# A two-block recommender on 8 cores: first norm moved into its own half and copied by ScalarE, end layers and scores by passes of 64 users

## The chip, the cores and the metric

The kernel runs on the 8 NeuronCores of one Trainium2 chip. Each core serves 256 of the 2048 users with the same program and all weights; the cores don't exchange anything. The metric is device microseconds of the slowest core, as the median of several executions.

## What is computed

Each user has 64 item ids. Ids are gathered from a table of 25,001 rows of 64 values, a position is added, and the padding id is masked. Two blocks of attention and feed-forward follow, then a last norm of the last token only, and the product with 25,000 output embeddings:

```python
mask = (input_ids != NUM_ITEMS)[..., None]
seq = (item_emb[input_ids] + pos_emb[None]) * mask
for i in range(2):                                  # NBLOCKS
    q = layernorm(seq, ln1_g[i], ln1_b[i])
    x = mha(q, seq, Wq[i], bq[i], Wk[i], bk[i], Wv[i], bv[i])   # one head, causal, key and query masks
    x = layernorm(x + q, ln2_g[i], ln2_b[i])
    x = relu(x @ W1[i] + b1[i]) @ W2[i] + b2[i] + x
    seq = x * mask
y = layernorm(seq, lnf_g, lnf_b)[:, -1, :] @ out_item_emb.T     # (users, 25000), float32
```

The output is 25.6 MB a core, the output table 6.4 MB.

## The kernel before

The 256 users of a core are 4 passes of 64 users. A pass has 4 lanes u of 16 users; a lane's 1024 tokens are 8 tiles of 128 tokens x 64 values, side by side in a 128x512 tile. Two lanes make a group g (0 or 1), so that there are eight groups (g, n) of 16 gathered tiles, in the order (0,0), (1,0), (0,1) ... (1,3).

GpSimd gathers tile after tile (line 1080) and adds position and mask (1088, 1090), with four gathers in flight. The other engines run the same list of 13 calls, `all_halves` (lines 1044 to 1058), each in its own version, `half_pe`, `half_act` and `half_dve`; every engine executes its instructions in the order written, and semaphores hold the engines together (`Steps` gives each step's count). I number the calls 0 to 12. A half may hold several parts, whose instructions are interleaved by hand:

- `zero=(g, n)`: statistics of a group's tokens on VectorE (`token_stats`, line 839), and their chain of 13 small instructions (`norm_step`, 775 to 811) that ends in the reciprocal root. The chain runs over `zero` and `second` at once.
- `first=(g, n)`: at the start of the half VectorE centres (819) and scales (823) the group's tokens; TensorE turns tokens and normalized tokens (`turn`, 429), ScalarE evicts them (712, 722); then the G product (608), values (617), sums (625) and scores (637), softmax on VectorE (861 to 891) and ScalarE (751).
- `second=(g, n)`: the rest of the first block for a group: attention product (572), residual (851), second norm (844, 853, 858), W1 (674), W2 (681), the next layer's input (894) and its turn (686).
- `rows=n` and `done=n`: the second block for the last tokens of pass n alone: norm, scores (660, 669, 670) and exponential (768) in `rows`; the attention product (561), A2 (913, 915) and x2 (947) in `done`.
- `end=c`: the end layers and last norm of a block c of 128 users (two passes): `end_dve`, `end_pe`, `end_act` (lines 431 to 498). Step b is a norm, yT, h, o the feed-forward, z the residual, c the last norm, fin the scale and `hid` the copy into the left operand of the scores.
- `table`: rounds of turning the output table into `embT` (296, 305), in halves 0 to 4.

Scores are cut into 100 items, 50 slices of 500 columns for each of the two blocks of 128 users. `multiply` (line 513) makes one matmul of an item: 64 rows of `embT` (even or odd items lie in the two row halves of TensorE) against 128 users. `leave` (524, 526) copies the bank into every other column of an output buffer, and SyncE stores a pair of items as 128 rows of 4,000 B (1067), from seven buffers in turn. Six PSUM banks take part; four of them serve the lanes until half 9. `slices` says at which points of halves 9 to 12 which items are placed; the rest, 50 items of the second block, comes after half 12, where ScalarE and VectorE evict in turn. The first block's end layers are in half 9, the second's in half 12.

## Time and profile before

| | us |
|---|---|
| median of 3 runs (lowest, highest) | 443.67 (442.26, 444.21) |
| the profiled execution | 441.46 |
| its span on the slowest core, core 6 | 439.7 |
| spans of the 8 cores | 437.7 to 439.7 |
| TensorE busy, share of the span | 291.9, 66% |
| VectorE busy | 256.6, 58% |
| GpSimd busy | 229.4, 52% |
| ScalarE busy | 166.0, 38% |

All numbers of the trace are of core 6. Times in it run from the first instruction. A busy share is a mean over stages with different limits: until about 269 us GpSimd gathers, from about 350 us the output is stored, and the two stretches hardly meet.

### The profile page before, as it was taken

To read this page: it belongs to the slowest core of one execution; us is meant where nothing else is said; L and a number is where in the kernel's file an instruction comes from. 1 tells how busy PE (TensorE), PEld (TensorE's weight loads), DVE (VectorE), ACT (ScalarE), POOL (GpSimd) and SP (SyncE) were. 2 spreads that over 40 slices of the span, in tenths; PEclk is the share of its full clock that TensorE was granted. 3 is DMA by queue.
4 is the path that set the end of the run, shared out by engine and by line. 5 is a ranking of instruction groups with operands and counts; after the bars stand their busy time and mean duration, and the time that the engine had idled before them with its cause. 6 is when DMAs were issued, how large, how long until landed. Compare 5 with 4: busy or idle time off the path is not lost.

```text
span 439.7 us, 6413 instructions; the slowest of 8 cores (437.7 to 439.7 us)
## 1 busy us (share of the span) xinstructions
PE 291.9 (66%) x2174; PEld 190.2 (43%) x2174; DVE 256.6 (58%) x971; ACT 166.0 (38%) x296; POOL 229.4 (52%) x414
## 2 busy tenths in 40 slices
PE   0014293070698787697976797979974868899770
PEld 0013272060476465464844556748553432534210
DVE  7451510660577586769795789697888331345440
ACT  1003131051146346237435235347441545377340
POOL 4888888888888888888888884000000000000000
PEclk9998686566599899699999699999997987899995
DMA  4126103010011000000000000000000093479998
GB/s 142 23 83 218 52 5 100 4 35 24 5 54 51 6 16 4 6 6 5 5 5 4 7 4 4 2 0 1 1 2 0 29 344 150 179 298 360 349 350 275
DMA packets 16374, 35.26 MB, mean 80 GB/s; under 512 B 6448, under 2 KB 8225, under 8 KB 16214
## 3 DMA queue, kind: packets, MB, share of 16 engines
q1 hardware_dynamic: 10176, 26.32, 16.7%
q10 hardware_dynamic: 2070, 7.52, 5.4%
q0 software_dynamic: 4096, 1.03, 1.5%
q8 instruction: 17, 0.28, 0.3%
q14 instruction: 15, 0.12, 0.1%
HBM read 12.42 MB, written 25.60 MB: 86 GB/s over the span
## 4 chain that ended last, share of the span: by engine, by line
POOL 46%; PE 21%; DVE 14%; issue 8%; DMA 6%; SPq 2%; ACT 1%; POOLq 0%; DVEq 0%; ACTq 0%
POOL s_tokens L1080 28%; POOL s_tokens L1088 9%; POOL s_tokens L1090 9%; DMA out_scores<-s_outs 4%; PE pl L513 4%; PE po L513 3%; PE pl L429 3%; SPq L1067 2%; DMA s_fill_row<-in_item_emb 2%; PE pl L608 1%; PE pl L572 1%; PE pr L561 1%; PE pl L617 1%; PE pm L625 1%; DVE s_work L858 1%
## 5 line engine op out<-in xcount | busy, mean ns | idle before, releaser
L1080 POOL DMA_INDIRECT s_tokens<-in_item_emb,s_idx_all x128 | 135.6, 1059 | 25.3 <-DVE s_tokens L358 5.2
L839 DVE BATCH_NORM_STATS2 s_bn<-s_tokens 128x6 f32<-128x64 f32 x128 | 17.5, 210 | 72.0 <-POOL s_tokens L1090 72.0
L429 PE MATMUL pl<-s_ident,s_work 128*128 128x128 f32 x192 | 29.8, 298 | 35.1 <-DVE s_work L891 23.3
L1090 POOL TENSOR_TENSOR s_tokens<-s_tokens,s_kept_all 128x64 f32<-128x64 f32 x128 | 43.1, 336 | 10.0
L1088 POOL TENSOR_TENSOR s_tokens<-s_tokens,s_pos 128x64 f32<-128x64 f32 x128 | 45.6, 357 | 3.4
L513 PE MATMUL pl<-s_embT,s_hid 64*128 64x500 f32 x120 | 40.0, 629 | 2.8 <-ACT s_outs L524 2.8
L429 PEld LDWEIGHTS pl<-s_ident,s_work 128*128 128x128 f32 x192 | 22.8, 151 | 41.4 <-DVE s_work L891 24.6
L524 ACT ACTIVATE s_outs<-pl 128x500 f32<-128x500 f32 x43 | 25.6, 634 | 21.3 <-DMA out_scores<-s_outs 9.6
L513 PE MATMUL po<-s_embT,s_hid 64*128 64x500 f32 x80 | 28.8, 670 | 1.5 <-ACT s_outs L524 1.5
L748 ACT ACTIVATE s_work<-pl,s_col 128x512 f32<-128x512 f32 x16 | 11.7, 775 | 36.1 <-PE pl L429 36.0
L733 ACT ACTIVATE s_work<-pl,s_cbias 128x512 f32<-128x512 f32 x16 | 11.0, 688 | 37.4 <-PE pl L608 37.4
L296 PE MATMUL po<-s_ident,s_outs 128*128 128x128 f32 (+1 forms) x100 | 18.6, 345 | 9.5 <-DMA s_outs<-in_out_emb 8.4
L429 PE MATMUL pl<-s_ident,s_VG 128*128 128x128 f32 x64 | 11.7, 338 | 19.3 <-DVE s_VG L851 19.3
L305 ACT ACTIVATE s_embT<-po 128x512 f32<-128x512 f32 (+1 forms) x25 | 14.2, 589 | 26.0 <-PE po L296 25.9
L513 PEld LDWEIGHTS pl<-s_embT,s_hid 64*128 64x128 f32 x120 | 13.8, 190 | 20.4 <-ACT s_outs L524 12.4
L524 ACT ACTIVATE s_outs<-po 128x500 f32<-128x500 f32 x32 | 18.5, 636 | 9.6 <-DMA out_scores<-s_outs 5.6
L608 PE MATMUL pl<-s_work,s_bd_m 128*128 128x512 f32 x32 | 21.8, 820 | 0.0
L844 DVE BATCH_NORM_STATS2 s_bn<-pl 128x6 f32<-128x64 f32 x128 | 19.1, 218 | 3.3 <-PE pl L429 3.2
L705 ACT ACTIVATE s_BLK<-pl 64x512 f32<-64x512 f32 x32 | 18.9, 591 | 5.5 <-PE pl L429 5.0
L296 PEld LDWEIGHTS po<-s_ident,s_outs 128*128 128x128 f32 (+1 forms) x100 | 14.9, 180 | 11.5 <-issue 11.0
L681 PE MATMUL pl<-s_work,s_bd_w 128*128 128x512 f32 x32 | 15.9, 618 | 4.7 <-ACT s_work L762 4.5
L637 PE MATMUL pl<-s_work 64*64 64x64 f32 x512 | 18.4, 221 | 0.0
(219 smaller groups left out, 613.6 us busy)
## 6 DMA issues: line engine op xcount, KB each, us to landing
out_scores<-s_outs SPq DMA_DIRECT2D x50, 500.0 KB, 5.9
s_outs<-in_out_emb ACTq DMA_DIRECT2D x12, 512.0 KB, 4.4
s_tokens<-in_item_emb,s_idx_all POOLq DMA_INDIRECT x128, 2.4
s_S<-in_const ACTq DMA_DIRECT2D x1, 1025.0 KB, 8.0
s_work<-in_ids SPq DMA_DIRECT2D x16, 4.0 KB
s_last_i<-in_ids SPq DMA_DIRECT2D x8, 0.1 KB
s_outs<-in_out_emb ACTq DMA_DIRECT2D x1, 106.0 KB
s_S<-in_rows SPq DMA_DIRECT2D x1, 96.0 KB
```

The lines of the kernel that those rows point to most:

```text
L296: m = nc.tensor.transpose(po[r % 2][:, a * P:a * P + n], raw[load % RAWS][0:n, at:at + 2, :].rearrange("p a f -> p (a f)"), ident[0:n, 0:n])
L429: m = nc.tensor.transpose(bank[:, x * P:(x + 1) * P], flat(tile, x * P, (x + 1) * P), ident[:])
L513: nc.tensor.matmul(banks[b][:, 0:NSL], hid[at, c * P:(c + 1) * P], embT[at, j * NSL:(j + 1) * NSL], start=True, stop=True).then_inc(produc ...
L524: m = nc.scalar.activation(to, banks[b][:, 0:NSL], ACT.Copy)
L608: nc.tensor.matmul(pl[u][:], bd["m"][:], QT[u][:], start=True, stop=True).then_inc(pe_g[g], 1)
L637: m = nc.tensor.matmul(pl[u][h, k * S:(k + 1) * S], G[v][h, k * S:(k + 1) * S], KT[u][h, k * S:(k + 1) * S], start=False, stop=(k == TILES ...
L705: nc.scalar.activation(BLK[v][h, :, h], pl[u][h, :].rearrange("p (k i) -> p k i", i=S), ACT.Copy).then_inc(act_g[g2], 1)
L839: m = nc.vector.bn_stats(bn[:, u, 1, t, :], SEQ(n0, u)[:, t, :])
L844: m = nc.vector.bn_stats(bn[:, u, 0, t, :], pl[u][:, t * D:(t + 1) * D])
L1080: nc.gpsimd.indirect_dma_start(out=tokens[:, q, t, :], out_offset=None, in_=item_emb, in_offset=bass.IndirectOffsetOnAxis(ap=idx_all[:, i: ...
L1088: nc.gpsimd.tensor_tensor(here, here, pos[:].unsqueeze(1).broadcast_to([P, PER, D]), ALU.add).then_inc(pos_added, 1)
L1090: nc.gpsimd.tensor_tensor(here, here, bc(kept_all[:, j * PER:(j + 1) * PER]), ALU.mult).then_inc(seq_made, 1)
```

## The change

- `zero` is gone. A half with `first` begins on VectorE with `first_norm`: the group's own statistics, a chain of its own (the second norm keeps its chain, under a new semaphore), the key flag, and the product -mean x rstd, `shift1`.
- The normalized tokens are no longer centred and scaled by VectorE in four instructions of 128x512. ScalarE makes them in 16 instructions of 128x64, `Identity` with the tile's rstd as scale and shift as bias, between its copy of the turned tokens and the eviction of their turned norm.
- End layers and scores go by passes of 64 users: `end=c` is now a pass. Norms of the end layers are one row wide per partition. b, yT, h, o and z lie in the half with `done` of the same pass, c, fin and `hid` in the next half with `rows`, and use PSUM tile `pr` instead of `pm`.
- An item is 2,000 columns for 64 users: four matmuls of 64x64 weights and 500 columns, one for each row half and each half of the output partitions, in a pair of banks. There are 13 items a pass (the last has half the columns), 52 in all. The first 19 use one pair of banks, the next seven two, the rest three. Each item is one output buffer, stored by two DMAs of 64 partitions each, rows of 4,000 B again: 104 DMAs instead of 50.
- Items stand at named points a to j of the halves 6 to 11, one at a point; 13 items are left after half 12.

```diff
-        def multiply(pe, group):
-            for k in group:
-                c, j, half = k // SLICES, k % SLICES // 2, k % 2
+        def multiply(pe, items):
+            for k in items:
+                c, at, w = window(k)
...
-                nc.tensor.matmul(banks[b][:, 0:NSL], hid[at, c * P:(c + 1) * P], embT[at, j * NSL:(j + 1) * NSL],
-                                 start=True, stop=True).then_inc(product, 1)
+                for half in range(2):
+                    for odd in range(2):
+                        h = slice(odd * D, odd * D + D)
+                        m = nc.tensor.matmul(banks[b + odd][half * BATCH:half * BATCH + BATCH, 0:w], hid[h, c * BATCH:(c + 1) * BATCH],
+                                             embT[h, at // 2 + half * w:at // 2 + half * w + w], start=True, stop=True, skip_group_check=True)
+                        if half == 1:
+                            m.then_inc(product, 1)
@@ half_pe @@
-            if done is not None:
-                multiply(pe, point("a2"))
+            multiply(pe, point("a"))
+            if done is not None:
                 pe.wait_ge(dve_row, DR.at(done, "p2T", PAIRS - 1))
...
             if end is not None:
-                end_pe(pe, end, "yT")
+                end_pe(pe, end, "fin")
             if second is not None:
...
+            multiply(pe, point("b"))
             if first is not None:
                 for v, u in lanes:
                     pe.wait_ge(act_g[g], AL[g].at(n, "keyT", v))
-                    pe.wait_ge(dve_g[g], DL[g].at(n, "hat1", v))
+                    pe.wait_ge(act_g[g], AL[g].at(n, "hat1", v))
                     turn(pl[u], XN[u]).then_inc(pe_g[g], 1)
...
+            if done is not None:
+                end_pe(pe, done, "yT")
+            multiply(pe, point("g"))
@@ half_act @@
+            leave(nc.scalar, point("a"))
             if end is not None:
...
+                end_act(act, end, "fin")
+            leave(nc.scalar, point("b"))
+            if first is not None:
+                act.wait_ge(dve_z[g], DZ[g].at(n, "shift"))
+                for v, u in lanes:
+                    for t in range(TILES):
+                        m = nc.scalar.activation(XN[u][:, t, :], SEQ(n, u)[:, t, :], ACT.Identity,
+                                                 scale=sz["rstd"][:, u, 1, t:t + 1], bias=shift1[g][:, v, t:t + 1])
+                    m.then_inc(act_g[g], 1)
...
+            leave(nc.scalar, point("i"))
             if rows is not None:
                 act.wait_ge(dve_row, DR.at(rows, "negmax"))
@@ half_dve @@
+            if first is not None:
+                first_norm()
             if end is not None:
-                end_dve(dve, end, "b")
...
+                end_dve(dve, end, "c")
...
             if second is not None:
                 scale(*lanes2[0])
                 scale(*lanes2[1])
...
+            if done is not None:
+                end_dve(dve, done, "b")
...
+            def first_norm():
+                token_stats(*lanes[0])
+                token_stats(*lanes[1])
+                dve.wait_ge(dve_b[g], n * WIDE + WIDE)
+                for name in CHAIN:
+                    norm_step(dve, name, {q: sz[q][:, mine, 1, :] for q in sz}, lambda i: bn[:, mine, 1, :, i],
+                              dve_z[g], lambda step: DZ[g].at(n, step))
+                nc.vector.tensor_scalar(kflag[g][:, 0:WIDE, 0:TILES], sz["sum"][:, mine, 1, :], 0.0, None, ALU.is_equal).then_inc(dve_z[g], 1)
+                dve.wait_ge(dve_z[g], DZ[g].at(n, "rstd"))
+                nc.vector.scalar_tensor_tensor(out=shift1[g][:], in0=sz["sum"][:, mine, 1, :], scalar=-0.5, in1=sz["rstd"][:, mine, 1, :],
+                                               op0=ALU.mult, op1=ALU.mult).then_inc(dve_z[g], 1)
@@ all_halves @@
-            for n in range(1, LAST - 1):
-                half(engine, first=(0, n + 1), second=(1, n), zero=(1, n + 1), done=n - 1)
-                half(engine, first=(1, n + 1), second=(0, n + 1), zero=(0, n + 2), rows=n)
...
+            for n in range(1, LAST - 1):
+                half(engine, first=(0, n + 1), second=(1, n), done=n - 1)
+                half(engine, first=(1, n + 1), second=(0, n + 1), rows=n, end=n - 1, slices=spread("bcdegi", 0))
+            half(engine, first=(0, LAST), second=(1, LAST - 1), done=LAST - 2, slices=spread("abcdehj", 6))
+            half(engine, first=(1, LAST), second=(0, LAST), rows=LAST - 1, end=LAST - 2, slices=spread("bcdegi", ITEMS))
+            half(engine, second=(1, LAST), done=LAST - 1, slices=spread("abcdehj", ITEMS + 6))
+            half(engine, rows=LAST, end=LAST - 1, slices=spread("bdfghi", 2 * ITEMS))
+            half(engine, done=LAST, slices=spread("abcdefj", 2 * ITEMS + 6))
+            half(engine, end=LAST)
@@ SyncE @@
+                    for half in range(2):
+                        sp.dma_start(out[c * BATCH:(c + 1) * BATCH, at + 2 * w * half:at + 2 * w * (half + 1)],
+                                     outs[k % SBUFS][half * BATCH:half * BATCH + BATCH, 0:2 * w]).then_inc(stored[k % SBUFS], 16)
```

The order of the points in a half on TensorE: a after the turn of the tokens, b after the attention product, c after the A2 turn, d after the G product, e after the first lane's scores, f after the second lane's, g after the second norm's turn, h after W1, i after the next layer's turn, j at the end. ScalarE has its evictions of an item at the point of the same name.

## Rows read from the trace of the kernel before

**Rows 1.** Page, the chain that ended last: share of the span by engine
```profile
POOL 46%; PE 21%; DVE 14%; issue 8%; DMA 6%; SPq 2%; ACT 1%; POOLq 0%; DVEq 0%; ACTq 0%
```

**Rows 2.** Table of waits: engine and line, waited for: us in total, times, longest
```profile
DVE s_bn L839 <- POOL s_tokens L1090: 72.0, 9, 14.2
```

**Rows 3.** Timeline of VectorE: start us, us, instruction, count [idle before, releaser]
```profile
144.37 1.11 DVE L839 BATCH_NORM_STATS2 s_bn<-s_tokens 128x6 f32<-128x64 f32 x8 [3.37 <-POOL s_tokens L1090]
...
177.04 1.11 DVE L839 BATCH_NORM_STATS2 s_bn<-s_tokens 128x6 f32<-128x64 f32 x8 [5.29 <-POOL s_tokens L1090]
...
206.73 1.41 DVE L819 SCALAR_TENSOR_TENSOR s_work<-s_sz_sum,s_tokens 128x512 f32<-128x512 f32 x2
...
242.53 1.11 DVE L839 BATCH_NORM_STATS2 s_bn<-s_tokens 128x6 f32<-128x64 f32 x8 [5.03 <-POOL s_tokens L1090]
...
270.34 1.29 DVE L819 SCALAR_TENSOR_TENSOR s_work<-s_sz_sum,s_tokens 128x512 f32<-128x512 f32 x2
...
296.25 1.29 DVE L819 SCALAR_TENSOR_TENSOR s_work<-s_sz_sum,s_tokens 128x512 f32<-128x512 f32 x2
```

**Rows 4.** Windows: stretch, length, busy PE, PEld, DVE, ACT, POOL; PEclk, DMA share, GB/s
```profile
296.25:324.00 27.75, 25.27 (x237) 17.52 (x235) 23.45 (x96) 15.66 (x28) 0.00 (x0) 1.00 0.00 1
...
347.70:356.00 8.30, 8.30 (x33) 4.22 (x32) 0.07 (x1) 7.74 (x16) 0.00 (x0) 1.00 0.62 244
...
356.00:383.20 27.20, 19.94 (x94) 9.09 (x95) 7.49 (x37) 9.73 (x20) 0.00 (x0) 0.75 0.55 209
...
396.30:439.70 43.40, 26.49 (x106) 9.77 (x102) 16.98 (x25) 17.43 (x29) 0.00 (x0) 0.89 0.95 333
```

**Rows 5.** Timeline of VectorE: last norm and `hid` of the second block
```profile
391.30 0.29 DVE L488 TENSOR_TENSOR s_VG<-pm,s_last_all 128x128 f32<-128x128 f32 x1 [0.94 <-PE pm L443]
...
394.45 0.42 DVE L473 TENSOR_TENSOR s_work<-s_VG,s_sz_rstd 128x256 f32<-128x256 f32 x1
...
396.00 0.30 DVE L496 COPY s_hid<-s_work 128x64 f32<-128x64 f32 x2 [1.13 <-ACT s_work L456]
```

**Rows 6.** Timeline of VectorE: two of its 17 copies in the tail
```profile
406.12 0.68 DVE L526 COPY s_outs<-po 128x500 f32<-128x500 f32 x1 [1.35 <-DMA out_scores<-s_outs]
...
429.70 0.68 DVE L526 COPY s_outs<-pl 128x500 f32<-128x500 f32 x1 [0.90 <-DMA out_scores<-s_outs]
```

**Rows 7.** ScalarE's lines by form: count, busy us, mean ns, idle before
```profile
L722 ACT ACTIVATE s_work<-pl,s_col 128x512 f32<-128x512 f32 x16 | 11.7, 775 | 14.9 <-PE pl L429 14.7
...
L728 ACT ACTIVATE s_rT<-pr 64x128 f32<-64x128 f32 x4 | 1.1, 264 | 3.0 <-PE pr L592 3.0
L452 ACT ACTIVATE s_VG<-pm,s_col 128x128 f32<-128x128 f32 x2 | 1.0, 491 | 2.4 <-PE pm L434 2.4
```

**Rows 8.** Timeline of ScalarE: two instructions in a row, and two evictions
```profile
301.26 1.45 ACT L722 ACTIVATE s_work<-pl,s_col 128x512 f32<-128x512 f32 x2 [0.66 <-PE pl L429]
...
396.49 1.12 ACT L524 ACTIVATE s_outs<-pl 128x500 f32<-128x500 f32 x2 [0.53 <-PE pl L513]
```

**Rows 9.** Timeline of TensorE: eight instructions in column groups, eight in row halves
```profile
312.63 1.06 PE L660 MATMUL pr<-s_S,s_G2B 128*32 128x512 f32 x8 [0.38 <-DVE s_G2B L989]
...
397.07 1.84 PE L513 MATMUL pl<-s_embT,s_hid 64*128 64x500 f32 x8
```

**Rows 10.** Timeline of TensorE: half 6 after its wait, then halves 7 and 8
```profile
244.23 0.45 PE L589 MATMUL pm<-s_ident,s_kflag 128*128 128x128 f32 x1 [5.35 <-DVE s_XLM L922]
245.40 1.97 PE L429 MATMUL pl<-s_ident,s_VG 128*128 128x128 f32 x8 [0.72 <-DVE s_VG L851]
247.16 3.04 PE L608 MATMUL pl<-s_work,s_bd_m 128*128 128x512 f32 x4
...
273.46 1.97 PE L572 MATMUL pl<-s_BLK,s_VG 128*64 128x128 f32 x32
...
276.51 1.04 PE L429 MATMUL pl<-s_ident,s_VG 128*128 128x128 f32 x8
...
302.48 1.88 PE L608 MATMUL pl<-s_work,s_bd_m 128*128 128x512 f32 x4
```

More of the change, by code:

```diff
@@ L528, in half_pe @@
-        def half_pe(pe, first=None, second=None, zero=None, rows=None, done=None, end=None, slices={}, table=((), ())):
+                    pe.wait_ge(left[b + 1], use - 1)
+                for half in range(2):
[5 more added lines that the diff above has]
+                            m.then_inc(product, 1)
@@ L529, in point, with half_pe @@
+        def half_pe(pe, first=None, second=None, rows=None, done=None, end=None, slices={}, table=((), ())):
             def point(name):
@@ L693, in half_pe, with half_act @@
                 m.then_inc(pe_row, 1)
-            multiply(pe, point("rest"))
-        def half_act(act, first=None, second=None, zero=None, rows=None, done=None, end=None, slices={}, table=((), ())):
+            multiply(pe, point("j"))
+        def half_act(act, first=None, second=None, rows=None, done=None, end=None, slices={}, table=((), ())):
             def point(name):
@@ L811, in norm_step, with half_dve @@
             m.then_inc(sem, 1)
-        def half_dve(dve, first=None, second=None, zero=None, rows=None, done=None, end=None, slices={}, table=((), ())):
+        def half_dve(dve, first=None, second=None, rows=None, done=None, end=None, slices={}, table=((), ())):
             if first is not None:
@@ L928, in half_dve @@
                 row_chain(2)
+            if end is not None:
+                end_dve(dve, end, "hid")
             if second is not None:
@@ L994, in half_dve @@
                 scale(*lanes2[1])
[L995 to L997 removed]
+            if done is not None:
+                end_dve(dve, done, "b")
             if rows is not None:
@@ new lines, in all_halves @@
+            half(engine, table=share(0))
+            half(engine, first=(0, 0), table=share(1))
+            half(engine, first=(1, 0), second=(0, 0), table=share(2))
+            half(engine, first=(0, 1), second=(1, 0), table=share(3))
+            half(engine, first=(1, 1), second=(0, 1), rows=0, table=share(4))
+            for n in range(1, LAST - 1):
+                half(engine, first=(0, n + 1), second=(1, n), done=n - 1)
+                half(engine, first=(1, n + 1), second=(0, n + 1), rows=n, end=n - 1, slices=spread("bcdegi", 0))
```

265 lines of the change are left out of this document (107 added, 158 removed).

## The prediction

> **What bounds the kernel now.** I read the chain of waits first. GpSimd's gathers hold 46% of the span, then TensorE and VectorE [rows 1]; the table of waits says where they bite: VectorE stood 72.0 us before the token statistics of line 839, waiting for gathered tokens [rows 2]. VectorE's own queue then gives the clock of the halves. I number the 13 calls in `all_halves` 0 to 12 and call the moment when VectorE begins a half its start. In half 6 it waits until 242.5 for the last tokens of group (0,3), and that is the last wait of this kind; half 7 starts at 270.3 and half 8 at 296.3 [rows 3]. From 242.5 on the chain is compute. Half 8 lasts to 324.0, and TensorE is busy in 25.27 of its 27.75 us at a granted clock of 1.00 (2.4 GHz) [rows 4]: whatever makes TensorE wait or adds to it there lengthens the half. Last comes the tail: the second block's `hid` is written at 396.0 [rows 5], and 25 of the 50 stores are still to go. VectorE's 17 copies from 406.12 to 429.70 start 23.58/16 = 1.47 us apart, each after a wait for a store [rows 6], so the stores set that pace; the stretch is 43.4 us at 333 GB/s [rows 4].
>
> **What the change can gain.** Today a half waits for the tokens of the next half's group; after it, for its own. Half 4 is released at 177.0 today by group (0,2) [rows 3], which then is half 5's affair. And only a quarter of the scores is left behind the last `hid`: 12.5 stores' worth (13 items, the last half as wide) where 25 stand now. At 1.47 us each the tail falls by 18.4 us, from 43.4 to 25.0. The 13 pairs of stores that will run during halves 6 and 7 share the DMA engines with gathers, but in the sum below those halves start 10 us or more behind their tokens; I cost that at nothing, and it would cost what it exceeds those 10 us by.
>
> **What it costs, piece by piece.**
> - f, the first norm on VectorE at the start of a half: 16 statistics, twice 1.11 less their overlap, 2.1 us [rows 3]; thirteen chain steps, of which the end norm from 391.30 to 394.87 [rows 5] has as many (3.57 less mask, statistics, centre and scale 1.3 is 2.2), 2.3 us; key flag, shift and waits 0.4. f = 4.8 us. It replaces centre and scale, twice 1.29 us [rows 3].
> - h, the copy on ScalarE: 16 instructions of 128x64 with scale and bias from memory. The nearest rows have both operands: 775 ns at 512 columns, 491 ns at 128 [rows 7]; two in a row take 1.45 us, so the second starts 0.10 us before the first ends [rows 8]. At 284/384 = 0.74 ns a column, 64 columns give 0.44 us, less 0.10 is 0.34; the 64x128 copy without such operands, 264 ns, pulls down [rows 7]. I take 0.30, so h = 4.8 us; bounds 16 x 0.16 = 2.6 us (that copy, overlapped) and 16 x 0.49 = 7.9 us.
> - The Trainium skill, "ScalarE: Activation LUTs", section "What ACT_TABLE_LOAD costs", gives 186 ns + 93 ns per such operand + 0.833 ns a column, less 93 ns of overlap; by it h would be 16 x 0.33 = 5.3 us.
> - I, one item on TensorE: eight instructions of 500 columns in four quadrants. Today eight in the two row halves take 1.84 us; eight of 512 columns in four column groups (line 660) take 1.06 us [rows 9]. I take 1.0 us, bounds 0.9 (twice today's overlap) and 2.0 (none beyond today's). Two evictions on ScalarE behind it, 1.1 us [rows 8].
> - c and b, the end norms, now one row wide and each inside a half on VectorE's path: c today is 3.57 us [rows 5], 3.3 after; b, without the mask, 2.9.
> - A stall of TensorE: after 5.35 us of waiting the residual's turn took 1.97 us and the G product 3.04, where undisturbed halves show 1.04 and 1.88 [rows 10]: 2.1 us per stall. Bounds 0 and 3.8 (the attention product at half the clock too).
>
> **Where they meet.** The order written in the halves matters more than the prices. In a half with `end` (6, 8) VectorE does f, then c, and TensorE has the `fin` transpose ahead of the attention product; so that product waits 4.8 + 3.3 = 8.1 us, and `fin` is 0.3. Product 2.0 [rows 10], item b 1.0, its evictions 1.1, which ScalarE has ahead of the copy, copy 4.8, turn 0.5: the normalized tokens are turned 17.8 us after the start. Half 8 has them at about 302.5 - 1.0 (the residual's turn) = 301.5, 5.2 after its start [rows 3, 10]. From there it needs 22.5 to its end at 324.0, and after the change also the items c, d, e, g at 1.0 each, and 1.3 for item i, whose evictions stand before the last exponential; with one stall of 2.1 the sum is 47.7 us, for 27.75.
> In a half with `done` and items (7): the turn of the tokens ends at 1.3, item a 1.0, the A2 product 2.4 and the attention product 2.0 make 6.7; item b, its evictions, copy and turn give 14.1 (today about 6.0, just ahead of the residual's turn at 276.5 [rows 3, 10]). Then today's 20.0 to 296.3, two items 2.0, b 2.9 ahead of the shifted scores, item h's evictions ahead of the Relu 1.1, z 0.4, one stall: 42.6, for 25.9.
> Half 5 has no items: f + h + 0.5 = 10.1, 20.0, b and z 3.9, a short stall 1.0: 35.0.
>
> **The sum.** Half 4 can end its first norm only after the tokens of 144.4 [rows 3]; 10.1, half 8's 22.5 and 1.9 for the table rounds (half 4 takes 29.7 from its release at 177.0 to 206.7, half 6 27.8 from 242.5 to 270.3 [rows 3]) end it at 179; halves 3 and 4 trail by what f and h add to each, some 2.5 us a half, so I take 184. Then 184 + 35.0 = 219, + 47.7 = 266.7, + 42.6 = 309.3, + 47.7 = 357.0 for the start of half 9, against 324.0 now. From there to the last `hid` it is 72.3 us today (396.3). After: no 16 matmuls ahead of the last rows (8.3 less [rows 4]) and no c and `fin` in half 9 (2.5 less), but four items 4.0, b 2.9, o, z and j 1.9; the last rows and the last end layer lose 30 old matmuls and gain 13 items and one c ahead of them, at the low clock which that stretch has today too (0.75 [rows 4]), about 4 less. That is 66, bounds 61 at full clock and 72. So `hid` at 423 and the end at 423 + 25 = 448 us. The profiled execution took 441.5 for a span of 439.7, 1.8 more, and the median of the three runs is 2.2 above that execution: 448 + 4.0 = **452 us**, 1.9% slower than 443.67. Half 9 starts 33 us later, 6 come back in halves 9 to 12 and 18.4 in the tail.
>
> **The rivals.**
> - A, the forecast: 446 to 458.
> - B, faster: TensorE keeps 2.4 GHz through the waits. Stalls then cost nothing (1.0 + 3 x 2.1) and halves 10 and 11 run at full clock (5): 452 - 12.3 = 440. With the copy near its lower bound it is 9 less still (2.2 in each of four halves), 431. It decides once half the stalls are free (446). For it: half 8 holds clock 1.00; against: the 5.35 us gap shows the loss [rows 10], and the waits that I find are 4 to 6 us.
> - C, slower still: stores from 64 partitions. Each store becomes two transfers of 64 rows of the same 4,000 B. No row shows one; by bytes each takes half of 1.47 us, if a row costs what two do now a full one, so an item takes 1.47 to 2.94 us and the tail grows by up to 12.5 x 1.47 = 18.4 us: 452 to 470, and 461 in the middle.
> The Trainium skill speaks against the change here: "SBUF — State Buffer", section "Door 1: The DMA port swizzle (why `[64,N]` ≈ `[32,N]`)", says that partitions 0 to 63 reach only half of the DMA ports and states 196 GB/s where 128 partitions have 328; its later section "Can I just issue two DMAs to hit both halves?" says that two such transfers together hardly gain. By that an item takes 1.47 x 328/196 = 2.46 us and the time is 452 + 12 = 464. No run here shows it yet.
> - D: quadrants overlap no better than today's row halves. Then I is 2.0, and some 24 items on the path add 24 us: 476. Against it stands line 660's overlap of four [rows 9].
>
> **How the numbers follow.** A 0.42, B 0.27, C 0.20, D 0.08, others 0.03. About 0.5% is what a measurement of this kernel can tell from no change: 441.5 to 445.9 is "same". B's upper part and A's lower edge reach into it: faster 0.27, same 0.12, slower 0.61. The range reaches from B with a cheaper copy to C above its middle, 433 to 468; the forecast's own is 446 to 458.
>
> **What would show it.** VectorE's statistics of the tokens should begin each half and wait for GpSimd no later than half 4. In halves 6 and 8 TensorE should stand about 5 us before the attention product and again some 6 us in two pieces before turning the normalized tokens, released by VectorE and by ScalarE; the halves should take 45 to 50 us. The 16 instructions of the copy should take 4 to 5.5 us. The tail should be near 25 us at 330 GB/s or more; a rate near 210 is C. Halves 6 to 8 at 40 us or less each, or a clock of 1.00 through them, would make the forecast wrong.

## The result and the profile after

The changed kernel takes 472.01 us (median of four runs, 471.69 to 473.21) against 442.97 for the kernel before beside it: a ratio of 1.068, with a 95% interval of 1.063 to 1.073. It is slower by 29 us; the forecast was 452 (433 to 468), so the direction was right and the time lies 4 us above the range. The profiled execution spans 470.4 us on its slowest core, core 0 (462.9 to 470.4 over the eight). Medians here are over all executions of a kernel; ratios and intervals leave out those in which the cores of one half of the chip ran at a lower clock than the others, and none is given where too few are left.

The page's chain of work that ended last, by engine, and the row of the table of waits that answers to [rows 2]:

```profile
PE 39%; DVE 24%; POOL 13%; ACT 13%; issue 6%; DMA 2%; SPq 1%; POOLq 0%; DVEq 0%
```

```profile
DVE s_bn L840 <- POOL s_tokens L1092: 18.9, 3, 14.1
```

GpSimd held 46% of the chain [rows 1] and now holds 13%; VectorE's wait for tokens fell from 72.0 us to 18.9. So the first aim is met: the halves no longer wait for the tokens of the next group. What took the place of that wait is compute. VectorE's timeline, rows that answer to [rows 3] and [rows 5] (statistics at the start of halves 5 to 8, the last copy of half 8, the last `hid`):

```profile
186.00 2.11 DVE L840 BATCH_NORM_STATS2 s_bn<-s_tokens 128x6 f32<-128x64 f32 x16
...
224.95 2.10 DVE L840 BATCH_NORM_STATS2 s_bn<-s_tokens 128x6 f32<-128x64 f32 x16
...
275.71 2.11 DVE L840 BATCH_NORM_STATS2 s_bn<-s_tokens 128x6 f32<-128x64 f32 x16
...
320.02 2.11 DVE L840 BATCH_NORM_STATS2 s_bn<-s_tokens 128x6 f32<-128x64 f32 x16
...
370.99 0.62 DVE L1028 TENSOR_TENSOR s_P2T<-pr,s_kept_now 128x64 f32<-128x64 f32 x4 [0.74 <-PE pr L697]
...
440.39 0.20 DVE L492 COPY s_hid<-s_tokens 128x64 f32<-128x64 f32 x1 [1.06 <-ACT s_tokens L461]
```

The starts of the halves stand in its first column: half 5 takes 39.0 us, half 6 50.8, half 7 44.3, half 8 51.6, and half 9 begins at 371.6 where it began at 324.0. From there to `hid` it is 69.0 us, and the tail takes 29.8.

Windows by stage (length, busy PE, PEld, DVE, ACT, POOL, granted clock, DMA share, GB/s): halves 6, 7 and 8, then three pieces of the beginning of half 8, then the stores of the tail; they answer to [rows 4].

```profile
225.00:275.70 50.70, 34.83 (x280) 21.72 (x284) 30.90 (x142) 25.63 (x54) 32.95 (x62) 0.87 0.23 58
275.70:320.00 44.30, 33.47 (x282) 20.75 (x282) 24.68 (x111) 25.30 (x52) 0.00 (x0) 0.88 0.30 78
320.00:371.60 51.60, 37.16 (x285) 23.23 (x289) 28.81 (x142) 26.05 (x55) 0.00 (x0) 0.82 0.24 60
...
324.00:328.00 4.00, 0.00 (x0) 0.00 (x0) 3.48 (x24) 1.18 (x3) 0.00 (x0) 0.66 0.06 14
328.40:332.10 3.70, 3.70 (x37) 3.33 (x36) 1.51 (x8) 0.46 (x1) 0.00 (x0) 0.50 0.02 4
...
341.00:347.00 6.00, 6.00 (x24) 2.92 (x23) 3.00 (x28) 2.62 (x5) 0.00 (x0) 0.61 0.28 64
...
444.50:470.40 25.90, 8.85 (x88) 2.88 (x80) 7.80 (x12) 7.24 (x12) 0.00 (x0) 0.76 0.76 248
```

Half 8 had a granted clock of 1.00 before. Now TensorE does nothing from 324 to 328, and the attention product behind that runs at 0.50, the lower of the two levels (1.2 GHz). The tail stores at 248 GB/s, between the 330 that I had forecast and the 210 that I had given for rival C. Here is the same beginning on TensorE (start, us, instruction, idle before and its releaser), which answers to [rows 10]:

```profile
328.03 0.48 PE L452 MATMUL pr<-s_ident,s_tokens 128*128 128x128 f32 x1 [4.88 <-DVE s_tokens L475]
328.44 3.68 PE L576 MATMUL pl<-s_BLK,s_VG 128*64 128x128 f32 x32
332.05 1.07 PE L514 MATMUL po<-s_embT,s_hid 64*64 64x500 f32 x8
337.09 1.08 PE L435 MATMUL pl<-s_ident,s_work 128*128 128x128 f32 x4 [3.98 <-ACT s_work L727]
339.74 1.09 PE L435 MATMUL pl<-s_ident,s_work 128*128 128x128 f32 x4 [1.56 <-ACT s_work L727]
...
340.97 1.95 PE L514 MATMUL po<-s_embT,s_hid 64*64 64x500 f32 x8
342.85 1.97 PE L435 MATMUL pl<-s_ident,s_VG 128*128 128x128 f32 x8
344.61 2.45 PE L606 MATMUL pl<-s_work,s_bd_m 128*128 128x512 f32 x4
```

and on ScalarE, `fin`, item b's two evictions and the 16 copies:

```profile
328.55 0.46 ACT L461 ACTIVATE s_tokens<-pr,s_col 128x128 f32<-128x128 f32 x1 [3.35 <-PE pr L452]
333.23 1.10 ACT L528 ACTIVATE s_outs<-po 128x500 f32<-128x500 f32 x2 [4.22 <-PE po L514]
334.20 5.39 ACT L727 ACTIVATE s_work<-s_tokens,s_shift,s_sz_rstd 128x64 f32<-128x64 f32 x16
```

TensorE waits twice, 4.9 us for VectorE (the first norm and c, ahead of `fin`) and then 4.0 and 1.6 for ScalarE's copy. The copy itself waited: ScalarE's rows stand in written order, `fin`, then item b, then the copy, so that it began at 334.2, 14 us into the half. Behind both waits TensorE is at half speed for a while: attention product 3.68 (1.97 undisturbed, [rows 10]), item c 1.95 (item b, at full clock, 1.07), the residual's turn 1.97 (1.04) and the G product 2.45 (1.88).

### The profile page after: what moved, and what is told of

It is laid out like the page before. It is cut to its first block, busy times and chain, and to the rows that moved or that the text cites. A ratio compares the mean times of both kernels' runs of the same rounds, so it can differ in the third digit from the quotient of the medians.

```text
span 470.4 us, 7179 instructions; the slowest of 8 cores (462.9 to 470.4 us)
## 1 busy us (share of the span) xinstructions
PE 308.5 (66%) x2382; PEld 196.8 (42%) x2402; DVE 252.7 (54%) x1077; ACT 217.2 (46%) x446; POOL 224.7 (48%) x414
## 3 DMA queue, kind: packets, MB, share of 16 engines
q0 software_dynamic: 4096, 1.04, 1.4%
## 4 chain that ended last, share of the span: by engine, by line
PE 39%; DVE 24%; POOL 13%; ACT 13%; issue 6%; DMA 2%; SPq 1%; POOLq 0%; DVEq 0%
POOL s_tokens L1082 8%; ACT s_work L727 8%; PE po L514 6%; PE pl L435 6%; PE pl L606 3%; PE pl L514 3%; ACT s_outs L528 3%; PE pl L615 2%; DVE s_bn L840 2%; POOL s_tokens L1090 2%; PE pl L576 2%; POOL s_tokens L1092 2%; PE pm L623 2%; PE pl L635 2%; PE po L302 2%
## 5 line engine op out<-in xcount | busy, mean ns | idle before, releaser
L435 PE MATMUL pl<-s_ident,s_work 128*128 128x128 f32 x192 | 35.6, 331 | 53.5 <-ACT s_work L727 42.4
L528 ACT ACTIVATE s_outs<-po 128x500 f32<-128x500 f32 (+1 forms) x57 | 31.5, 605 | 54.4 <-PE po L514 52.9
L435 PEld LDWEIGHTS pl<-s_ident,s_work 128*128 128x128 f32 x192 | 25.8, 167 | 64.7 <-ACT s_work L727 48.5
L1090 POOL TENSOR_TENSOR s_tokens<-s_tokens,s_pos 128x64 f32<-128x64 f32 x128 | 44.2, 345 | 3.5
L727 ACT ACTIVATE s_work<-s_tokens,s_shift,s_sz_rstd 128x64 f32<-128x64 f32 x128 | 43.2, 427 | 4.9 <-DVE s_shift L851 3.7
L1092 POOL TENSOR_TENSOR s_tokens<-s_tokens,s_kept_all 128x64 f32<-128x64 f32 x128 | 40.6, 317 | 10.0
L514 PE MATMUL po<-s_embT,s_hid 64*64 64x500 f32 (+1 forms) x248 | 37.8, 673 | 0.8 <-DVE s_hid L492 0.8
L840 DVE BATCH_NORM_STATS2 s_bn<-s_tokens 128x6 f32<-128x64 f32 x128 | 17.1, 208 | 18.9 <-POOL s_tokens L1092 18.9
L302 PE MATMUL po<-s_ident,s_outs 128*128 128x128 f32 (+1 forms) x100 | 20.9, 377 | 8.8 <-DMA s_outs<-in_out_emb 8.2
L528 ACT ACTIVATE s_outs<-pl 128x500 f32<-128x500 f32 (+1 forms) x34 | 18.7, 598 | 15.6 <-PE pl L514 12.8
L514 PE MATMUL pl<-s_embT,s_hid 64*64 64x500 f32 (+1 forms) x168 | 23.3, 648 | 0.8 <-DVE s_hid L492 0.8
L757 ACT ACTIVATE s_work<-pl,s_col 128x512 f32<-128x512 f32 x16 | 11.7, 775 | 25.0 <-PE pl L435 24.9
L710 ACT ACTIVATE s_BLK<-pl 64x512 f32<-64x512 f32 x32 | 18.9, 591 | 6.4 <-PE pl L435 5.6
L880 DVE SCALAR_TENSOR_TENSOR s_st_qs<-s_sz_sum,s_gsum,pm 128x16 f32<-128x16 f32 x8 | 1.8, 231 | 36.3 <-PE pm L623 34.0
L683 PE MATMUL pl<-s_work,s_bd_w 128*128 128x512 f32 x32 | 17.8, 683 | 4.5 <-ACT s_work L772 4.3
L742 ACT ACTIVATE s_work<-pl,s_cbias 128x512 f32<-128x512 f32 x16 | 11.0, 687 | 18.4 <-PE pl L606 11.1
L676 PE MATMUL pl<-s_work,s_bd_w 128*128 128x512 f32 x32 | 18.8, 718 | 0.9 <-issue 0.4
```

Source lines behind the costliest of these rows:

```text
L302: m = nc.tensor.transpose(po[r % 2][:, a * P:a * P + n], raw[load % RAWS][0:n, at:at + 2, :].rearrange("p a f -> p (a f)"), ident[0:n, 0:n])
L435: m = nc.tensor.transpose(bank[:, x * P:(x + 1) * P], flat(tile, x * P, (x + 1) * P), ident[:])
L514: m = nc.tensor.matmul(banks[b + odd][half * BATCH:half * BATCH + BATCH, 0:w], hid[h, c * BATCH:(c + 1) * BATCH], embT[h, at // 2 + half * ...
L528: m = nc.scalar.activation(to, banks[b + odd][:, 0:w], ACT.Copy)
L710: nc.scalar.activation(BLK[v][h, :, h], pl[u][h, :].rearrange("p (k i) -> p k i", i=S), ACT.Copy).then_inc(act_g[g2], 1)
L727: m = nc.scalar.activation(XN[u][:, t, :], SEQ(n, u)[:, t, :], ACT.Identity, scale=sz["rstd"][:, u, 1, t:t + 1], bias=shift1[g][:, v, t:t ...
```

## Experiments

Lengths of halves are differences of starts on VectorE's timeline of the slowest core, as above, in us. One is not: half 6 of the kernel before is counted from its release by the tokens at 242.5, as the prediction has it. From its first instruction it takes 36.7 us, and that is what the other rows of its column compare with:

```profile
233.62 1.42 DVE L819 SCALAR_TENSOR_TENSOR s_work<-s_sz_sum,s_tokens 128x512 f32<-128x512 f32 x2
```

| kernel | half 6 | half 7 | half 8 | half 9 begins | last `hid` | end | median |
|---|---|---|---|---|---|---|---|
| before [rows 3 to 5] | 27.8 from its release | 25.9 | 27.8 | 324.0 | 396.3 | 439.7 | 443.0 |
| first norm alone | 40.2 | 34.2 | 36.1 | 329.0 | 401.2 | 444.5 | 447.6 |
| passes alone | 41.0 | 36.1 | 39.8 | 356.6 | 426.7 | 456.7 | 458.6 |
| **changed kernel** | 50.8 | 44.3 | 51.6 | 371.6 | 440.6 | 470.4 | 472.0 |
| item b behind the copy | 45.7 | 40.2 | 45.4 | 358.1 | 428.2 | 457.8 | 460.2 |
| that, c behind the residuals, a lane's copy on VectorE | 45.9 | 36.3 | 45.9 | 344.7 | 413.5 | 442.8 | 444.7 |
| first norm alone, on two engines | 35.2 | 32.5 | 36.1 | 315.2 | 390.9 | 433.7 | 434.2 |

### The two parts, each alone

The first norm's part put into the kernel before:

```diff
-            if zero is not None:
-                token_stats(*lanes0[0])
-            if zero is not None:
-                token_stats(*lanes0[1])
+            if first is not None:
+                first_norm()
...
+                        m = nc.scalar.activation(XN[u][:, t, :], SEQ(n, u)[:, t, :], ACT.Identity,
+                                                 scale=sz["rstd"][:, u, 1, t:t + 1], bias=shift1[g][:, v, t:t + 1])
```

> The kernel before with the first part of the change alone: the first norm's statistics and chain at the start of the half that uses them, 16 copies on ScalarE; end layers, items and stores as before. Theory 1 (the end layers and items inside the halves make the time, the first norm only shifts it): halves 4 to 6 begin earlier, since none waits for the next half's tokens, and each half from 5 on is some 5 us longer (f 5.3 and the copy 5.4 in place of 2 x 1.3 on VectorE), so half 9 begins at 318 to 330 where it began at 324: 438 to 450 us. Theory 2 (the copy on ScalarE is what lengthens the halves): some 10 us more per half, half 9 at 340 or later, 457 us or more.

The changed kernel with the first norm as it was before (`zero`, centre and scale on VectorE):

```diff
-            if first is not None:
-                first_norm()
+            if zero is not None:
+                token_stats(*lanes0[0])
+            if zero is not None:
+                token_stats(*lanes0[1])
...
```

> The changed kernel with the first norm put back: statistics a half ahead, centre and scale on VectorE; end layers, items and stores by passes of 64 users. Theory 1: half 6 begins at 242 as before the change, halves 6 to 8 take some 38 to 42 us each (6 to 7 items of 1.0, c and b 3 us each, one or two stretches at the lower clock), half 9 begins near 360 and the time is 458 to 466 us, most of the way from 443 to 472. Theory 2: halves 6 to 8 stay below 33 us, half 9 begins before 342 and the shorter tail leaves 435 to 445.

Measured: 447.62 us for the first norm alone (1.011, 1.005 to 1.017), 458.6 for the passes alone (1.036, 1.030 to 1.041). In both the starts of halves 7, 8 and the copies that end half 8 are:

```profile
258.64 2.11 DVE L837 BATCH_NORM_STATS2 s_bn<-s_tokens 128x6 f32<-128x64 f32 x16
...
292.88 2.12 DVE L837 BATCH_NORM_STATS2 s_bn<-s_tokens 128x6 f32<-128x64 f32 x16
...
328.41 0.61 DVE L1028 TENSOR_TENSOR s_P2T<-pr,s_kept_now 128x64 f32<-128x64 f32 x4
```

```profile
280.75 1.28 DVE L822 SCALAR_TENSOR_TENSOR s_work<-s_sz_sum,s_tokens 128x512 f32<-128x512 f32 x2
...
316.83 1.27 DVE L822 SCALAR_TENSOR_TENSOR s_work<-s_sz_sum,s_tokens 128x512 f32<-128x512 f32 x2
...
355.98 0.62 DVE L1029 TENSOR_TENSOR s_P2T<-pr,s_kept_now 128x64 f32<-128x64 f32 x4 [0.29 <-PE pr L694]
```

Both parts lengthen the halves, and nearly in sum: half 7 by 8.3 and 10.2, together 18.5, where the changed kernel has 18.4 more than before; half 8 by 8.4 and 12.0, together 20.4, where it has 23.8. The first time lies inside what theory 1 expected and yet for another reason: I had expected some 5 us a half, the rows show over 8. It comes out only 5 us behind the kernel before since its halves no longer wait for tokens and start that much sooner. The passes alone came out as theory 1 had them, but for half 7 (36.1, expected 38 to 42).

### Item b ahead of the copy

```diff
-                half(engine, first=(1, n + 1), second=(0, n + 1), rows=n, end=n - 1, slices=spread("bcdegi", 0))
-            half(engine, first=(0, LAST), second=(1, LAST - 1), done=LAST - 2, slices=spread("abcdehj", 6))
-            half(engine, first=(1, LAST), second=(0, LAST), rows=LAST - 1, end=LAST - 2, slices=spread("bcdegi", ITEMS))
+                half(engine, first=(1, n + 1), second=(0, n + 1), rows=n, end=n - 1, slices=spread("cdefgi", 0))
+            half(engine, first=(0, LAST), second=(1, LAST - 1), done=LAST - 2, slices=spread("acdefhj", 6))
+            half(engine, first=(1, LAST), second=(0, LAST), rows=LAST - 1, end=LAST - 2, slices=spread("cdefgi", ITEMS))
```

> The changed kernel with item b of halves 6 to 8 moved behind the copy (points c d e f g i and a c d e f h j). In half 8 ScalarE had the shift at about 325.3 and began the copy at 334.2, behind the evictions of item b, which waits for c, fin and the attention product. If this order holds the copy, it begins right behind fin, near 329, and halves 6 and 8 are 4 to 5 us shorter, half 7 some 3 to 4, less 1 us each for the item that then runs where TensorE has no wait: 461 to 465. If the wait only moves (another one ends as late): 470 to 474.

Measured: 460.19 us (1.039, 1.032 to 1.045), 12 us less than the changed kernel, a little more than expected. In half 8, which begins at 312.7 here, ScalarE's copy follows `fin` at once:

```profile
321.21 0.46 ACT L461 ACTIVATE s_tokens<-pr,s_col 128x128 f32<-128x128 f32 x1 [3.33 <-PE pr L452]
321.57 5.39 ACT L727 ACTIVATE s_work<-s_tokens,s_shift,s_sz_rstd 128x64 f32<-128x64 f32 x16
```

8.9 us into the half, where it was 14.2. The three halves are 5.0, 4.1 and 6.2 us shorter, and that is with the item run elsewhere in the same half. The edit moves the item's matmuls on TensorE as well as its evictions on ScalarE; what the rows show of it is a copy that begins 5.3 us earlier. One item's place in the written order was worth 12 us.

### c and fin ahead of the attention product

```diff
                 residual(*lanes2[1])
                 row_chain(4)
+                if end is not None:
+                    end_dve(dve, end, "c")
                 attention_stats(*lanes2[0], chain=5)
                 attention_stats(*lanes2[1], chain=9)
+                if end is not None:
+                    end_dve(dve, end, "hid")
...
```

TensorE and ScalarE have `fin` behind the turn of the normalized tokens, and the items of halves 6 and 8 stand at d to i.

> The changed kernel with c, fin and hid of halves 6 and 8 moved behind the waits: VectorE does c after the residuals (where it stood 11 us idle in half 8), TensorE and ScalarE do fin after the turn of the normalized tokens, and the first items stand at points d e f g h i (half 7: a c d e f h j). Against the run with only item b moved (460.2) this frees the attention product and the copy from c: some 4 us less in halves 6 and 8 each, 450 to 454. If the wait only moves (hid late for item d, VectorE late for the second norm), 458 to 462.

Measured: 453.97 us (1.024, 1.019 to 1.030), as expected. The rows of this run are of core 4, which takes 446.3 us like four others (445.8 to 446.9), and not of the slowest core, 457.0. On core 4 half 8 begins at 302.95; its copy starts at 308.02, right behind the first norm, and TensorE has turned the normalized tokens at 314.66, 11.7 us into the half, where the changed kernel needs 20.8. The half itself is hardly shorter than in the run before (45.2 for 45.4, with halves 6 and 7 at 43.8 and 37.0): the items have moved into its later part, and what they hold there stays open.

### The copy on two engines

```diff
...
-                for v, u in lanes:
+                for v, u in lanes[0:1]:                    # ScalarE: 8 copies
                     for t in range(TILES):
...
+                v, u = lanes[1]                            # VectorE, at the end of first_norm
+                nc.vector.scalar_tensor_tensor(out=XN[u][:], in0=bc(sz["sum"][:, u, 1, :]), scalar=-0.5, in1=SEQ(n, u),
+                                               op0=ALU.mult, op1=ALU.add).then_inc(dve_z[g], 1)
...
+                nc.vector.tensor_tensor(XN[u][:], XN[u][:], bc(sz["rstd"][:, u, 1, :]), ALU.mult).then_inc(dve_z[g], 1)
```

> The kernel with c behind the residuals, and in it the second lane's normalized copy made by VectorE in two instructions of 128x512 (1.4 us) right behind the first norm, so that ScalarE has 8 copies (2.7 us) and not 16 (5.4). If the copy's time on ScalarE is on the path of every half, each of the halves 4 to 8 is some 2 to 2.5 us shorter than in the kernel with c moved alone: 8 to 12 us less than that, 440 to 446. If VectorE's 1.4 us at the half's start cost as much as they bring, the two are within 3 us of each other.

Measured: 444.72 us (1.004, 1.001 to 1.007), 9.3 less than with c moved alone, as expected. Now the same step in the kernel before, with the first norm's part alone:

> The kernel before with the first norm's part alone, as in the run at 447.6, but the second lane's copy on VectorE. If the copy is on the path of halves 4 to 8, some 2 us less in each: 436 to 440, faster than before. If GpSimd's tokens hold the halves instead once they are shorter, no more than 3 us come out: 444 to 447.

Measured: **434.22 us (0.976, 0.968 to 0.983)**, faster than both kernels and a little below what I expected; four of the six executions took 431.9 to 435.5 us, the other two 455.8 and 465.4. Starts of halves 7 and 8, the end of half 8 and the last `hid`, then ScalarE's copy and TensorE's turn of the normalized tokens in half 8:

```profile
246.57 2.10 DVE L840 BATCH_NORM_STATS2 s_bn<-s_tokens 128x6 f32<-128x64 f32 x16
...
279.06 1.11 DVE L840 BATCH_NORM_STATS2 s_bn<-s_tokens 128x6 f32<-128x64 f32 x8
...
314.57 0.61 DVE L1036 TENSOR_TENSOR s_P2T<-pr,s_kept_now 128x64 f32<-128x64 f32 x4
...
390.58 0.30 DVE L499 COPY s_hid<-s_work 128x64 f32<-128x64 f32 x2 [1.13 <-ACT s_work L459]
```

```profile
283.84 2.76 ACT L729 ACTIVATE s_work<-s_tokens,s_shift,s_sz_rstd 128x64 f32<-128x64 f32 x8 [0.43 <-DVE s_shift L851]
...
286.74 1.07 PE L432 MATMUL pl<-s_ident,s_work 128*128 128x128 f32 x8 [3.30 <-ACT s_work L729]
```

The halves are still longer than before (32.5 and 36.1 for 25.9 and 27.8), but half 9 begins 8.8 us sooner, and the tail of 42.8 us is the old one of 43.4. So the first norm in its own half can pay; it is the 16 copies in a row that ate it up. The expected 2 us a half came out in halves 6 (40.2 to 35.2) and 7 (34.2 to 32.5); half 8 of this core is as long as with 16 copies, 36.1.

### TensorE kept busy in its waits

```diff
+                if first is not None and slices:
+                    fill(pe, slices["b"][0], 7)             # 7 x 4 matmuls of 64x500, table data; second kernel: 5
                 end_pe(pe, end, "fin")
...
+                    if slices:
+                        fill(pe, slices["c"][0], 6 if v == 0 else 3)     # second kernel: 3 and 1
                     pe.wait_ge(act_g[g], AL[g].at(n, "hat1", v))
```

> The changed kernel with TensorE kept busy in its two long waits of halves 6 to 8: 28 matmuls of 64x500 on table data into a free pair of banks ahead of fin, 24 and 12 ahead of the two turns of the normalized tokens; their results are overwritten by the next item. Nothing else moves. If the lower clock behind the waits is what costs (attention product 3.7 for 2.0, item c 1.95 for 1.07, the residual's turn 1.97 for 1.04, G product 2.45 for 1.88: some 4 us in half 8), halves 6 and 8 come out 3 to 5 us shorter, half 7 some 2 to 3: 460 to 466. If the work put in delays as much as the clock gives, or the clock falls all the same, 470 to 478.

> The kernel with TensorE kept busy in its waits, with less work put in: 20 matmuls ahead of fin, 12 and 4 ahead of the two turns, in place of 28, 24 and 12. There, on an undisturbed core, the attention product took 1.97 again (3.68 in the changed kernel), item c 1.07 (1.95), the residual's turn 1.09 (1.97) and the G product 1.88 (2.45), some 4 us, but the fillers ran 6.1, 5.3 and 2.8 us, past the releases, and the half was as long as before. If the clock stays up with the smaller fill, the 4 us come out: 3 to 4 us less in halves 6 and 8, some 2 in half 7, 461 to 465. If the filler must run to the release for that, or the next wait ends as late anyway, 469 to 474.

Their executions spread too far for a ratio: the first took 484 to 496 us, the second 464.5 to 488.3. The profiled execution of the second, at 470.2, tells more than its time. TensorE on core 4, half 8, which begins at 312.3 there:

```profile
320.58 1.97 PE L590 MATMUL pl<-s_BLK,s_VG 128*64 128x128 f32 x32
...
330.08 0.66 PE L435 MATMUL pl<-s_ident,s_work 128*128 128x128 f32 x4 [0.85 <-ACT s_work L743]
...
330.77 1.07 PE L514 MATMUL po<-s_embT,s_hid 64*64 64x500 f32 x8
331.77 1.09 PE L435 MATMUL pl<-s_ident,s_VG 128*128 128x128 f32 x8
332.70 1.88 PE L622 MATMUL pl<-s_work,s_bd_m 128*128 128x512 f32 x4
```

Every one of the four groups is back at its undisturbed time. The normalized tokens are turned 18.4 us after the start (20.8 in the changed kernel, 17.8 by my sum), and halves 6 to 8 took 48.5, 40.7 and 48.0 us there (50.8, 44.3 and 51.6 on the slowest core of the changed kernel, 51.6, 44.2 and 50.6 on its core 4). That shows what the two waits cost through the clock. Whether it makes a faster kernel stays open: two of the five executions, 464.5 and 470.2 us, lie below the changed kernel's 471.7 to 473.2, three above it, at 478.0 to 488.3. In the profiled one cores 2 and 3 took 468.3 us at a mean clock of 0.832 and 0.858, core 4 456.9 at 0.865 and core 7 452.7 at 0.893. Core 7 is 15.6 us below cores 2 and 3, and the slowest core sets the time. On core 3 W2 of half 7 stood at the lower level again:

```profile
309.74 3.63 PE L699 MATMUL pl<-s_work,s_bd_w 128*128 128x512 f32 x4 [1.86 <-ACT s_work L788]
```

It took 3.63 us behind a wait of 1.86 (1.98 in half 8 of the changed kernel). Why cores of one program part in this way stays open.

### The stores

Four kernels on the rate. The changed kernel with whole items stored to rows of 128, in other places of the output:

```diff
-                    for half in range(2):
-                        sp.dma_start(out[c * BATCH:(c + 1) * BATCH, at + 2 * w * half:at + 2 * w * (half + 1)],
-                                     outs[k % SBUFS][half * BATCH:half * BATCH + BATCH, 0:2 * w]).then_inc(stored[k % SBUFS], 16)
+                    f = k - k // ITEMS
+                    r, x = (f % 2, f // 2 * 2 * NSL) if w == NSL else (c % 2, (STORES - PASSES) * NSL + c // 2 * NSL)
+                    sp.dma_start(out[r * P:(r + 1) * P, x:x + 2 * w], outs[k % SBUFS][:, 0:2 * w]).then_inc(stored[k % SBUFS], 16)
...
```

> The changed kernel with one transfer for an item, all 128 partitions to 128 rows of the output (4,000 B each, the same bytes); the scores land in other places of the output than the reference has them, everything else is as in the changed kernel. If transfers from 64 partitions hold the tail, it goes from 29.8 to some 22 us at 340 to 350 GB/s, and the time to 464. If not, 470 to 474.

The kernel before with each store split:

```diff
-                    sp.dma_start(out[c * P:(c + 1) * P, at:at + 2 * NSL], outs[q % SBUFS]).then_inc(stored[q % SBUFS], 16)
+                    for half in range(2):
+                        h = slice(half * BATCH, half * BATCH + BATCH)
+                        sp.dma_start(out[c * P + half * BATCH:c * P + half * BATCH + BATCH, at:at + 2 * NSL],
+                                     outs[q % SBUFS][h, :]).then_inc(stored[q % SBUFS], 16)
...
```

> The kernel before with each of its 50 stores split into two transfers of 64 partitions, as the changed kernel has them; nothing else is changed. If 64-partition transfers hold the rate at 248 GB/s as in the changed kernel's tail (350 before, 355 with whole items of 128 rows), the tail of 25 stores (12.8 MB) takes some 52 us where it took 37 beyond its start: 455 to 460. If the rate belongs to something else of the changed kernel, 441 to 445.

Measured: whole items 466.82 us (1.054, 1.049 to 1.060), 5.2 less than the changed kernel; split stores 456.72 (1.035, 1.027 to 1.042), 13.6 more than the kernel before. The window over the tail's stores of the first, then two of VectorE's copies in the tail of the second, which answer to [rows 6], then windows over stores of the kernel before and of the second:

```profile
446.00:463.90 17.90, 8.92 (x88) 2.86 (x80) 7.88 (x12) 7.34 (x12) 0.00 (x0) 0.88 0.94 355
```

```profile
405.60 0.68 DVE L526 COPY s_outs<-pl 128x500 f32<-128x500 f32 x1 [1.22 <-DMA out_scores<-s_outs]
...
439.89 0.68 DVE L526 COPY s_outs<-pl 128x500 f32<-128x500 f32 x1 [1.23 <-DMA out_scores<-s_outs]
```

```profile
405.00:439.00 34.00, 17.79 (x64) 5.41 (x60) 11.55 (x17) 10.52 (x17) 0.00 (x0) 0.87 0.98 333
...
415.00:454.00 39.00, 15.55 (x44) 4.38 (x44) 9.51 (x14) 8.67 (x14) 0.00 (x0) 0.74 0.76 258
```

The rate is 355 GB/s against 248, and the first kernel's tail takes 23.2 us where the changed kernel's takes 29.8. In the second these are 19 copies, 34.29/18 = 1.91 us apart, where the pace was 1.47. The same bytes in rows of the same length move faster in one transfer from 128 partitions than in two from 64, in both kernels: what rival C supposed is shown from both sides. What makes it so isn't shown: a split store is also two transfers of half the size, and no run here has twice as many transfers from 128 partitions each. The last two rows say where the time goes. The DMA engines were busy 0.98 and 0.76 of the time for 333 and 258 GB/s, the same busy time for a byte, so the split stores leave the engines idle and don't slow their work on a byte.

The changed kernel with one transfer an item and the right places (two stretches of columns as the outermost dimension in memory):

```diff
+                    sp.dma_start(out[c * BATCH:(c + 1) * BATCH, at:at + 4 * w].rearrange("p (h x) -> h p x", h=2),
+                                 outs[k % SBUFS][:, 0:2 * w])
```

> The changed kernel with one transfer of 128 partitions for an item (64 rows in two stretches of columns, 4,000 B each, to the same places) in place of two of 64 partitions. If transfers from 64 partitions are what holds the tail (29.8 us from hid to the end, 248 GB/s in its last 25.9 us, where the kernel before had 350), the tail falls to some 22 us and the time to 464. If the rate does not hang on the partitions of a transfer, tail and time stay: 470 to 474.

Measured: 752.35 us (1.706). The window from 400 to 700 us, in which TensorE is busy for 66 of 300 us:

```profile
400.00:700.00 300.00, 66.01 (x312) 19.85 (x313) 27.32 (x109) 32.23 (x63) 0.00 (x0) 0.55 0.13 51
```

51 GB/s, and a mean busy share of the 16 DMA engines of 0.13, which is 2 of 16. The Trainium skill, "DMA: Bandwidth & Descriptors", section "Why a DMA increments its semaphore by 16 and not by 1", says that a transfer is dealt out by the slowest dimension of its access patterns; with two stretches there, two engines work. This run agrees. As a test of rival C it tells nothing.

Last, the two halves of the tail's items in two queues, in the kernel with one lane on VectorE:

```diff
...
+                    nc.scalar.dma_start(out[c * BATCH:(c + 1) * BATCH, at + 2 * w:at + 4 * w],
+                                        outs[k % SBUFS][BATCH:P, 0:2 * w]).then_inc(stored[k % SBUFS], 16)
```

> The kernel with c behind the residuals and one lane on VectorE (444.7), the last 13 items' upper 64 partitions stored from ScalarE's queue while SyncE's queue stores the lower 64. If the two halves of an item move one after the other only because they stand in one queue, both at once reach the rate of a whole item and the tail loses some 6 us: 437 to 440. If the rate of transfers from 64 partitions does not come back by pairing them, 443 to 446.

Measured: 441.27 us (0.995, 0.992 to 0.998), 3.4 less than the same kernel with one queue. The tail from `hid` at 413.5 to the end takes 25.8 us for 29.3. The windows over the stores, with one queue and with two:

```profile
417.50:442.80 25.30, 8.80 (x88) 2.91 (x80) 7.67 (x12) 7.16 (x12) 0.00 (x0) 0.77 0.80 254
...
417.50:439.30 21.80, 11.09 (x88) 2.58 (x80) 7.69 (x12) 6.98 (x12) 0.00 (x0) 0.73 0.89 295
```

That is 295 GB/s for 254, less than halfway to 355. Neither side of the expectation was quite it.

## Why the prediction was wrong, step by step

Direction, mechanism and most prices held. Two terms were too small, the stall and the tail, and with smaller ones they add up to the 20 us by which the time was missed:

| piece | predicted | measured | missed |
|---|---|---|---|
| start of half 5 | 184 | 186.0 | 2.0 |
| half 5 | 35.0 | 39.0 | 4.0 |
| half 6 | 47.7 | 50.8 | 3.1 |
| half 7 | 42.6 | 44.3 | 1.7 |
| half 8 | 47.7 | 51.6 | 3.9 |
| half 9 to the last `hid` | 66 | 69.0 | 3.0 |
| tail | 25.0 | 29.8 | 4.8 |
| around the span, to the median | 4.0 | 1.6 | -2.4 |

- **Prices that held.** c and f let `fin` go 8.0 us after the start of half 8 (8.1 predicted). An item takes 1.07 us at full clock (1.0), which refutes rival D; its evictions 1.10 (1.1). The copy takes 5.39 (4.8), well inside its bounds. The figure of the Trainium skill, "ScalarE: Activation LUTs", section "What ACT_TABLE_LOAD costs", gave 5.3, nearer than mine: I had let a copy without operands pull the price down, and the row with operands was the better neighbour.
- **The failed step: "with one stall of 2.1".** I had named two waits in halves 6 and 8 and charged the lower clock once. The rows show it behind both: product 1.7, item c 0.9, the residual's turn 0.9, the G product 0.6, together 4.1, above the 3.8 that I had as the upper bound. That bound was too low by its own rows: 2.1 and a doubled attention product, 1.97 more, make 4.1. The filled kernel shows the other side: with the clock up these 4.1 us are gone on core 4. In half 5, where I had charged 1.0, the same turn and product take 5.1 us for 2.9, and W1 behind a wait for b another 3.58 for 1.88:

```profile
198.13 1.91 PE L435 MATMUL pl<-s_ident,s_VG 128*128 128x128 f32 x8
199.84 3.15 PE L606 MATMUL pl<-s_work,s_bd_m 128*128 128x512 f32 x4
...
215.86 0.30 PE L440 MATMUL pr<-s_ident,s_tokens 128*64 128x128 f32 x1 [2.70 <-DVE s_tokens L473]
216.00 3.58 PE L676 MATMUL pl<-s_work,s_bd_w 128*128 128x512 f32 x4
...
314.52 3.33 PE L683 MATMUL pl<-s_work,s_bd_w 128*128 128x512 f32 x4 [1.86 <-ACT s_work L772]
```

In half 6 product, item c, turn and G product take 3.20, 1.95, 1.97 and 2.18, 3.3 us more than at full clock; in half 7 the item and the turn behind the copy take 1.95 and 1.77 and W2, the last row above and behind a wait of its own, 3.33 for 1.98, 3.0 more. So halves 5 to 8 pay 3.8, 3.3, 3.0 and 4.1 where I had charged 1.0 and three times 2.1: some 7 of the 12.7 us that they were missed by. The copy's 0.6 in each is 2.4 more; the remaining 3 or so aren't taken apart.

- **The other failed step: the tail "at 1.47 us each".** I kept today's pace in the forecast and gave the slower one to rival C with a chance of 0.20. The slower pace came true, at 1.91 us for a pair in the kernel with split stores, inside C's 1.47 to 2.94. The price is 4.8 us here, 5.2 by the run with whole items, and not the 9 of C's middle; with whole items the tail is 23.2 us, below the 25.0 of the forecast. The Trainium skill, "SBUF — State Buffer", section "Door 1: The DMA port swizzle (why `[64,N]` ≈ `[32,N]`)", had the sign right; its 196 for 328 GB/s, stated for transfers of 1 MiB, would be a factor of 1.67, and the stores, in transfers of 250 and 500 KB, show 355/248 = 1.43. The same page of the Trainium skill, section "Can I just issue two DMAs to hit both halves?", has 6% for a pair at once over a single transfer; two queues gave 295/254 = 1.16 over one queue here.
- **Rival B** asked that TensorE keep 2.4 GHz through the waits. The windows have a granted clock of 0.87, 0.88 and 0.82 over halves 6 to 8, and 0.50 behind the first wait of half 8. It fell.
- **From half 9 to `hid`** I was 3 us short; no run here takes that stretch apart.
- **The margin around the span**, 4.0 us, had 2.2 from the median standing above the profiled execution. It was 1.6 in all here, and so hides 2.4 us of what the other terms missed.

What would have made a better kernel, though not another forecast, was in front of me: ScalarE's written order. I priced "item b 1.0, its evictions 1.1, which ScalarE has ahead of the copy" as 2.1 us in the chain, and that sum was right. What I didn't do was to ask what the copy could have done in that time: in half 8 its operands were there at 325 and it stood until 334.2, and 12 us of the 29 hung on item b's place alone.

## What to carry to other kernels

When work is moved into a loop that TensorE bounds, count the waits that it makes there one by one and charge the lower clock behind each where rows of the same kernel show it behind one. Read the written order of the engine that produces the awaited operand: an eviction for somebody else ahead of it can cost more than the operand itself. And store the end of a kernel in whole transfers of 128 partitions, with a long dimension outermost: against pairs from 64 partitions that was worth 5 us of 472 in one kernel and 14 of 443 in the other.

## What the runs showed of the hardware beyond that

- One transfer whose outermost dimension is 2 ran at 51 GB/s with a busy share of 0.13 on the DMA engines, and made a kernel 1.7 times as long.
- Two transfers from 64 partitions each reach 248 to 258 GB/s one behind the other in one queue and 295 in two queues, where one from 128 partitions reaches 333 to 355. In the kernel before and the one with split stores the DMA engines' busy share falls with the rate, 0.98 to 0.76.
- With TensorE filled in its waits the granted clock was 0.96 in each of halves 6 to 8 on core 4, yet the cores of that execution ended 15.6 us apart (452.7 to 468.3). In the profiled execution without the fill it was 7.5 (462.9 to 470.4), and in another with it 6.5 (456.2 to 462.7), so that the fill parts the cores isn't shown.
